# Attention with split bf16 products: the tiles of a pair turned together on TensorE

## The edit

TensorE's turns move. Before, every step turns one tile, u+11. After, an even step turns two tiles, u+11 and u+12, between the two full score products of its pair, and an odd step turns none: it has only its value product or projection. No instruction is added or removed, and the other engines' programs are as before.

```diff
@@ -1126,8 +1126,9 @@
                 pair = there(u + LS) and (u + LS) % 2 == 0
                 if pair:
                     scores(it, u + LS)
-                if there(u + LT):
-                    turn(it, u + LT)
+                for i in range(2):
+                    if (u + LS) % 2 == 0 and there(u + LT + i):
+                        turn(it, u + LT + i)
                 if pair:
                     scores(it, u + LS + 1)
                     high_parts(u + LS)
```

## The program it belongs to

```python
scores = jnp.einsum('bhqd,bhkd->bhqk', q, k) * SCALE
dist = jnp.abs(pos[None, :] - pos[:, None])
kb = -p * jnp.log1p(a * dist)
attn = jax.nn.softmax(scores + kb[None], axis=-1)
out = jnp.einsum('bhqk,bhkd->bhqd', attn, v)
out = out.transpose(0, 2, 1, 3).reshape(B, S, H * D)
return out @ out_w.T
```

## Baseline

| | |
|---|---|
| time, median of 3 runs | 1758.61 us (1758.58 to 1759.21) |
| the profiled execution, span | 1760.7 us |
| PE busy | 1610.9 us (91%) |
| DVE busy | 1495.5 us (85%) |
| ACT busy | 1179.3 us (67%) |
| POOL busy | 1414.7 us (80%) |
| L1153 bias and maximum, DVE, 512 times | 620.5 us, 1220 ns each |
| L1235 exponential, ACT, 512 times | 588.3 us, 1149 ns each |
| L1242 copy of a turned tile, ACT, 256 times | 254.1 us, 992 ns each |
| L1168 copy of a turned tile, DVE, 256 times | 172.7 us, 675 ns each |
| L1083 turns, PE, 4096 transposes | 314.0 us, 220 ns each, overlapping |

### Profiler output for the unedited kernel

One profiled execution on the slowest core, in us unless ns is written; L12 is line 12 of the kernel. 1 busy time (PEld: TensorE's weight loads), 2 busy tenths in 40 slices (PEclk: granted clock), 3 DMA queues, 4 the chain that ended last, 5 costly groups with the idle time before them and its releaser, 6 DMA issues. The chain is left out here.

```text
span 1760.7 us, 39063 instructions
## 1 busy us (share of the span) xinstructions
PE 1610.9 (91%) x11906; PEld 892.0 (51%) x12064; DVE 1495.5 (85%) x3046; ACT 1179.3 (67%) x1807; POOL 1414.7 (80%) x820
## 2 busy tenths in 40 slices
PE   5879989857999999999999999999999999689988
PEld 3435654423555555555555555555555555345656
DVE  8779978996988989898898989898898989577766
ACT  6536434536877778777877877787877877644431
POOL 6667846857999999999999999999999999553445
PEclk9899999988999999999999999999999999899999
DMA  5466856768989889889889889989989988500110
GB/s 167 147 187 185 226 153 169 197 197 192 177 193 217 189 178 231 181 185 227 183 187 221 188 176 219 194 184 210 198 191 196 212 178 170 122 18 1 31 31 25
DMA packets 735171, 296.46 MB, mean 168 GB/s; under 512 B 630192, under 2 KB 697778, under 8 KB 735104
## 3 DMA queue, kind: packets, MB, share of 16 engines
q1 hardware_dynamic: 732304, 292.17, 74.0%
q0 software_dynamic: 2048, 3.15, 0.9%
q10 hardware_dynamic: 768, 0.53, 0.1%
HBM read 101.34 MB, written 58.85 MB: 91 GB/s over the span
## 5 line engine op out<-in xcount | busy, mean ns | idle before, releaser
L1271 POOL TENSOR_TENSOR probs_lo<-probs 128x1024 bf16<-128x1024 f32 x512 | 954.1, 1894 | 79.9 <-ACT probs L1235 79.4
L1235 ACT ACTIVATE probs<-scores,neg_max 128x1024 f32<-128x1024 f32 x512 | 588.3, 1149 | 219.9 <-DVE neg_max L1153 211.2
L1153 DVE CUSTOM_DVE_ANT_0 scores<-score_ps,bias_tab 128x1024 f32<-128x1024 f32 x512 | 620.5, 1220 | 76.9 <-issue 69.8
L1083 PEld LDWEIGHTS turn_ps<-ident_bf,probs 128*128 128x128 bf16 x4096 | 261.3, 98 | 146.0 <-issue 55.9
L1067 PE MATMUL score_ps<-x 128*128 128x512 bf16 x866 | 273.6, 383 | 49.0 <-PEq L294 18.2
L1083 PE MATMUL turn_ps<-ident_bf,probs 128*128 128x128 bf16 x4096 | 314.0, 220 | 0.2
L1102 PE MATMUL pv_ps<-probs_t_hi,v_hi_lo 128*128 128x512 bf16 x1024 | 263.6, 380 | 0.3 <-DVE share L1185 0.3
L1242 ACT COPY probs_t_hi<-turn_ps 128x1024 bf16<-128x1024 bf16 x256 | 254.1, 992 | 0.0
L439 POOL TENSOR_TENSOR qk_parts<-rotated,qk_parts 128x1024 bf16<-128x1024 f32 x64 | 137.6, 2154 | 87.4 <-ACT qk_parts L872 86.9
L1168 DVE COPY probs_t_hi<-turn_ps 128x1024 bf16<-128x1024 bf16 x256 | 172.7, 675 | 0.8 <-PE turn_ps L1083 0.8
L1589 POOL TENSOR_TENSOR q_state<-state,q_t 128x1024 f32<-128x1024 f32 x32 | 75.8, 2368 | 108.5 <-PE s_ps L1767 81.9
(11 more groups left out here) (236 smaller groups left out, 2321.9 us busy)
## 6 DMA issues: line engine op xcount, KB each, us to landing
x<-qk_parts SPq DMA_DIRECT2D x192, 256.0 KB, 3.3
qk_parts<-qk_parts SPq DMA_DIRECT2D x252, 128.0 KB, 2.6
v_hi_lo<-v_parts SPq DMA_DIRECT2D x64, 256.0 KB, 3.0
bias_tab<-bias_by_distance SPq DMA_DIRECT2D x64, 240.0 KB, 3.8
v_parts<-bias_tab SPq DMA_DIRECT2D x52, 256.0 KB, 2.9
probs_t_lo<-probs_lo SPq DMA_TRANSPOSE x512, 3.2
v_stacked<-v_three SPq DMA_DIRECT2D x72, 32.0 KB, 2.0
g<-in_x SPq DMA_DIRECT2D x4, 512.0 KB, 6.4
```

Source lines behind the costliest of these rows:

```text
L1083: mm = pe.transpose(tp[n % 2][:, k, :], PRB[n % NP][:, k * P:k * P + P], ident16[:])
L1153: v.tensor_tensor_reduce(SB[n % 2][:], sp_[n % 2][:], TB[s][:, j:j + S], -SCALE, 3.0e38, ALU.add, ALU.min, neg_max[:, n % 16:n % 16 + 1]). ...
L1235: act.activation(PR[n % NP][:], SB[n % 2][:], ACT.Exp, bias=neg_max[:, m:m + 1], scale=-1.0, accum_out=row_sum[:, m:m + 1]).then_inc(exped, 1)
L1271: g.tensor_tensor(LQ[n % NL][:], PR[n % NP][:], PRB[n % NP], ALU.subtract).then_inc(low_made, 1)
```

## Timing with the edit

New time over old: 1.116, so slower.

The changed kernel takes 1966.33 us (median of 4 runs, 1963.77 to 1966.56), against 1758.91 us for the kernel before: a ratio of 1.116, 95% interval 1.114 to 1.118. It is 207 us slower. The profiled execution spans 1964.8 us.

What follows compares the result with a forecast made beforehand. A chain through ScalarE's exponential and copy was taken to bound the attention loop at 5.25 us; 3.7 plus 0.2 us per eight tiles, times 64 groups, make 250 us more, giving 2005 us, range 1945 to 2045.

Steps and rivals of the forecast that it cites:

- TensorE's own work as the pace before: Attention stage before the change: TensorE 97% busy, VectorE 90%, GpSimd 93%, so the pace is close to TensorE's own work.
- The chain: Even tile P's earlier turn waits for P's exponential and P-2's copy behind it; P+2's high parts and next bias pass wait.
- the turn's wait for the exponential: Even tile P's turn waits for P's exponential as well as the copy; only the whole loop was sized, 5.25 us.
- The size of one loop: Attention loop from bias pass to bias pass: terms sum to 5.5 us, taken as 5.25 because neighbouring pairs look shorter.
- The three intervals: Between even bias passes, 3.41, 4.28 and 4.39 us before; to grow by 1.84, 0.97 and 0.86, together 3.7 us.
- bias start to exponential start: First term of the loop, from a bias pass's start to the exponential's start: 1.40 us (910.59 to 911.99).
- turn to next score product: Loop term for the turn, ahead of the second score product: about 0.6 us.
- score product to bias pass: Last loop term, second score product to the next bias pass: 1.28 us (913.70 to 914.98).
- The growth of a group: Eight tiles in the attention stage take 3.9 us more; 64 such groups make 250 us.
- the fourth: Interval with VectorE's take-out work, long already; VectorE copies tile 6 after two bias passes there, adding 0.2 us.
- The way to the other side: ScalarE's copies done before TensorE's second turn; two saved switches per pair, about 0.05 us, give 1745 us; chance of faster 0.02.

## Looking back

### Why the prediction was right, and where its sizes were off

**TensorE's own work as the pace before: right for two of four intervals.** The prediction took the whole stage, in which TensorE was 97% busy, to go at about TensorE's own pace. From tile 4 to tile 6 that is so: where ScalarE's copies came first and only tile 2's turn was late, one turn more fell there, 0.41 us of work, and the interval was 0.44 us longer, with no wait for another engine. There and from tile 6 to tile 0 VectorE waited for TensorE's scores before the change (0.21 and 1.29 us in one group). The interval from tile 0 to tile 2 was 5.31 us in every run and is filled by VectorE. In the one from tile 2 to tile 4 TensorE had room; in the kernel before, its second score product there waited for VectorE's second bias pass:

```profile
905.33 0.11 PEld L1067 LDWEIGHTS score_ps<-x 128*128 128x128 bf16 x2 [0.27 <-DVE neg_max L1153]
```

With odd steps of value products alone, but the even turn placed after the high parts, the kernel took 1763.79 us, 0.2% above the kernel before: the grouping by itself costs next to nothing.

**The chain: right, and it is the main cause.** The prediction said that the turn of even tile P, put ahead of the second score product, would wait for the copy of tile P-2, which stands behind the exponential of P in ScalarE's program, and that score product, high parts and next bias pass would wait behind it. In the trace after the change TensorE is idle 206.7 us ahead of turns, 155.6 us of it until ScalarE's copy ends. With nothing changed but ScalarE's order, its even copies ahead of the exponential, the time fell from 1966.33 to 1810.16 us, ratio to the kernel before 1.028 instead of 1.116. Some 155 of the 207 us are therefore the copy's place in ScalarE's queue. ScalarE had time for it at no cost: it was idle for 1.6 us ahead of the exponential behind which the copy waited. The waits do not add up to the loss one by one: another 50.6 us of the 206.7 were waits for VectorE's copy, and removing those gained nothing, as told below.

**The remaining 50 us: not priced apart.** The prediction named the turn's wait for the exponential but had one sum for the whole loop. With the copy out of the way a shorter chain was left, from bias pass over exponential, turn, score product and high parts to the next bias pass, 4.05 us long. Only the interval between the bias passes of tiles 2 and 4, the one without value products, had been shorter than that, 3.41 us; the others stayed within 0.1 us of before. 0.64 us times 64 groups is 41 of the 50 us. Moving that one turn after the high parts as well brought this interval back to 3.42 us, but the time to 1794.04 us only, since the next interval then held three turns and grew by about 0.44 us of TensorE's work. Only with all four even turns after the high parts, and the copies where they were, was the time back, at 1763.79 us. So the order of the turns matters in two ways: through what a turn waits for, and through which interval its work falls into.

**The size of one loop: 5.25 us predicted, about 5.0 measured.** The three intervals that the chain rules are 4.88 to 5.31 us long, 4.98 us on average over two groups. Three terms were a little high: bias start to exponential start was taken as 1.40 us and is mostly 1.26 us; turn to next score product was taken as 0.6 and is 0.41 us when TensorE comes to it idle; score product to bias pass was taken as 1.28 us and is 1.02 (0.58 + 0.44) to 1.32 us. The first and the third had been read from one interval, tile 6 to tile 0 in the longer of the two kinds of group; in the other kind the kernel before too had 1.26 us from bias start to exponential start and 0.45 us, not 0.74, from high parts to bias pass. After the change that same interval is the 5.31 us one, with 1.40 and 1.32 us in it. The shortest form of the loop adds up exactly: 1.26 + 1.15 + 1.04 + 0.41 + 0.58 + 0.44 = 4.88 us.

**The growth of a group: 3.9 us predicted, 3.1 measured.** Predicted were 3.7 us for the three intervals and 0.2 us for the fourth. Over two groups the three intervals grew from 23.75 to 29.89 us, which is 3.07 us for each group, and the fourth stayed at 5.31 us. The 0.2 us were wrong: there VectorE's own work, two bias passes, two copies and its part of the output, fills the interval, and TensorE's new wait for VectorE's copy of tile 6 hides behind it. With that copy moved ahead too, TensorE's wait of about 0.8 us in each group vanished and the time stayed the same (1806.23 against 1810.16 us, intervals overlapping). 3.07 times 64 makes 196 us, and the stage grew by 199.7 us; with 3.9 times 64 the prediction had 250 us. Added to the 1758.6 us of before that makes 2008 us, and not quite the 2005 us that it stated.

**The way to the other side: not taken.** The rival was that copies are done before TensorE comes to the second turn, and that fewer switches between forms of work on TensorE save about 0.05 us per pair, for 1745 us. With the turn after the high parts TensorE hardly waited for a copy (0.7 us of matmul waiting in 900 us), and the kernel took 1763.79 us, never below 1762 us. No run shows the saving of 0.05 us: the intervals in that run were those of the kernel before within 0.01 us.

### What to carry to other kernels

Moving an instruction on a saturated engine can be dear although no work is added: list what it waits for at the new place, and for each of these what stands ahead of it in the other engine's program, since a ready copy behind an unready exponential is not ready. Put the work that frees a buffer ahead of the work that waits for new data, when the buffer's contents are older. Price an interval by what fills it: here the waits for ScalarE's copies lengthened the three intervals that they fell into by about 1 us each, and a wait of 0.8 us for VectorE's copy cost nothing in the interval where VectorE was full.

### What was not expected of the hardware

The same interval of the chain has two lengths in the two groups of a loop round: tile 4 to tile 6 takes 5.04 us in one and 4.89 us in the other, tile 6 to tile 0 takes 5.31 and 4.88 us, with the same listed instructions at the same durations. The difference lies in hand-overs, such as 0.74 us against 0.44 us from the start of the high parts to the next bias pass, and is also there in the kernel before (groups of 17.39 and 16.98 us). What makes it was not tried. The granted clock stayed at 1.00 from 600 us to the end of the attention stage although TensorE fell from 97 to 85% busy with a wait of up to 1.1 us ahead of nearly every even turn.
